# Source one-hots of a run in one VectorE comparison, with ScalarE left to take out sums

## The diff under test

DVE makes all four `hot_src` of a run in one `tensor_tensor` comparison of 128 by 4 by 125 elements, ahead of the run's four `hot_key`; both of its inputs are copies in 16 bits (`src_low16`, `col_iota16`), the source's one read with a step of 0 along the 125 columns. `hot_src` has two sets of four, taken in turn by run. ACT makes no `hot_src`; it only takes out sums. PE finds its set by a register.

```diff
-                hot_src = q("hot_src", [128, RUN, P + 1], BF16)
+                hot_src = q("hot_src", [128, 2 * RUN, P + 1], BF16)
+                iota16 = q("col_iota16", [128, P], FP16)
+                src16 = q("src_low16", [128, CHUNKS_PAD], FP16)
...
+                def half_of(run):
+                    return nc.s_assert_within(run & 1, 0, 1, skip_runtime_bounds_check_because="it is one bit")
...
+                    nc.vector.tensor_copy(iota16[:], col_iota[:, 0:P]).then_inc(prepared, 1)
+                    nc.vector.tensor_copy(src16[:], src_low[:]).then_inc(prepared, 1)
...
                                     dve.wait_ge(hot_used, n * RUN + (j + 1))
-                                    if j < RUN - 1:
-                                        nc.vector.tensor_scalar(hot_src[:, j, 0:P], col_iota[:, 0:P],
-                                                                src_low[:, ds(chunk, 1)], None, ALU.is_equal)
+                                    if j == 0:
+                                        nc.vector.tensor_tensor(
+                                            hot_src[:, ds(half_of(n) * RUN, RUN), 0:P],
+                                            src16[:, ds(chunk, RUN)].unsqueeze(2).to_broadcast([128, RUN, P]),
+                                            iota16[:].unsqueeze(1).to_broadcast([128, RUN, P]), ALU.is_equal)
...
+                                    sources = hot_src[:, ds(half_of(before + i) * RUN + j, 1), :].rearrange("p a c -> p (a c)")
                                     pe.wait_ge(hot_ready, (before + i) * RUN + (j + 1))
-                                    if j == RUN - 1:
-                                        pe.wait_ge(act_hot_ready, before + i + 2)
                                     for b, e in ((0, 512), (512, GW)):
-                                        last = nc.tensor.matmul(sums[:, b:e], hot_src[:, j, :], hot_key[:, j, b:e],
+                                        last = nc.tensor.matmul(sums[:, b:e], sources, hot_key[:, j, b:e],
                                                                 start=False, stop=True, skip_group_check=True)
...
-                    act.sem_inc(act_hot_ready, 1)
-                    make_sources(0)
-                    with act.Fori(0, T - 1) as tile:
+                    with act.Fori(0, T) as tile:
                         for k in range(TG):
-                            make_sources(tile * TG + k + 1)
                             _, _, _, upto = ranges_of(mybir.EngineType.Activation, tile * TG + k)
                             take_out(tile, k, upto)
...
```

More of the change, by code:

```diff
@@ L443, in graph_kernel @@
                 deg_sqrt = q("deg_sqrt", [P, T])
-                apart_sq = q("src_apart_sq", [128, P], BF16)
                 over = q("pair_over", [128, OWNERS])
@@ L454, in graph_kernel @@
                 hot_ready = sem("hot_ready")
-                squared = sem("src_squared")
-                act_hot_ready = sem("act_hot_ready")
                 hot_used = sem("hot_used")
@@ L488, in _ @@
                     nc.vector.memset(over_bias[:], -EXACT).then_inc(prepared, 1)
-                    dve.wait_ge(prepared, 3)
+                    nc.vector.tensor_copy(iota16[:], col_iota[:, 0:P]).then_inc(prepared, 1)
+                    nc.vector.tensor_copy(src16[:], src_low[:]).then_inc(prepared, 1)
+                    dve.wait_ge(prepared, 5)
                     with dve.Fori(0, T) as tile:
@@ L496, in _ @@
                                     chunk = nc.s_assert_within(
-                                        first + i * RUN + j, 0, CHUNKS_PAD - 1, skip_runtime_bounds_check_because=(
+                                        first + i * RUN + j, 0, CHUNKS_PAD - RUN + j, skip_runtime_bounds_check_because=(
                                             "a group's runs end with its last chunk, or a run after the first"))
@@ L547, in _ @@
                 def _(act):
-                    act.wait_ge(prepared, 3)
+                    act.wait_ge(prepared, 5)
                     act.sem_inc(group_out, TG)
@@ L551, in _ @@
                         act.sem_inc(stored[k], 16)
[L553 to L567, removed]
                     def take_out(tile, k, upto):
```

## What the kernel has to compute

```python
edge_index = jnp.stack([src, dst])      # 2 x 100000, dst sorted
...
loops = jnp.arange(n, dtype=edge_index.dtype)
src = jnp.concatenate([edge_index[0], loops])
dst = jnp.concatenate([edge_index[1], loops])
deg = jax.ops.segment_sum(jnp.ones_like(dst, jnp.float32), dst, num_segments=n)
dinv = jnp.where(deg > 0, jax.lax.rsqrt(deg), 0.0)
norm = dinv[src] * dinv[dst]
...
msg = norm[:, None] * hw[src]
return jax.ops.segment_sum(msg, dst, num_segments=n) + b
```

## Where the time went without the edit

| what | value |
| --- | --- |
| time, median of 3 runs | 5385.42 us (5384.58 to 5389.1) |
| profiled execution: its time, its span | 5389.11 us, 5387.4 us |
| one-hot matmuls of the build, first and last start | 78.9 us, 681.9 us |
| DVE busy in the stretch 78 to 684 us | 545.77 of 606 us |
| PE, ACT busy in the same stretch | 490.77 us, 388.94 us |
| granted clock of TensorE in the same stretch | 1.00 |
| `hot_key` comparisons (L504) | 1104, 462.3 us busy |
| `hot_src` comparisons on DVE (L502) | 828, 212.1 us busy |
| squares and relus on ACT (L561, L565), one each a run | 276 and 276, 110.5 us and 110.8 us busy |
| taking sums out on ACT (L574, L577) | 125 and 125, 98.0 us and 85.3 us busy |
| DVE over the whole span | 2387.3 us busy, 44% |

### One profiled run, no edit

One profiled execution on the slowest core, in us unless ns is written; L12 is line 12 of the kernel. 1 busy time (PEld: TensorE's weight loads), 2 busy tenths in 40 slices (PEclk: granted clock), 3 DMA queues, 4 the chain that ended last, 5 costly groups with the idle time before them and its releaser, 6 DMA issues. The chain is left out here.

```text
span 5387.4 us, 92692 instructions
## 1 busy us (share of the span) xinstructions
PE 4038.7 (75%) x24382; PEld 2929.6 (54%) x24433; DVE 2387.3 (44%) x6349; ACT 1467.4 (27%) x3183; POOL 580.8 (11%) x667
## 2 busy tenths in 40 slices
PE   4888754997899896544628288089897889979999
PEld 1444433664785883323416155079793349947776
DVE  6988878887102111731405021520304555633333
ACT  2566714775101003000102032020000014423333
POOL 1000002000000000045362701000002110000000
PEclk9999956877898999656759599589998989979999
DMA  2111211222340430010101111344240000010000
GB/s 90 45 69 74 95 30 47 86 90 70 143 150 28 166 138 3 8 37 12 40 8 38 11 46 38 114 163 159 107 178 30 0 0 1 0 23 12 12 12 24
DMA packets 134062, 322.83 MB, mean 60 GB/s; under 512 B 47723, under 2 KB 85135, under 8 KB 119466
## 3 DMA queue, kind: packets, MB, share of 16 engines
q1 hardware_dynamic: 117742, 300.20, 15.9%
q0 software_dynamic: 14000, 10.47, 1.3%
q10 hardware_dynamic: 2224, 11.01, 0.5%
HBM read 246.14 MB, written 76.96 MB: 60 GB/s over the span
## 5 line engine op out<-in xcount | busy, mean ns | idle before, releaser
L504 DVE TENSOR_SCALAR hot_key<-col_iota,edge_key,neg_group 128x625 bf16<-128x625 int16 x1104 | 462.3, 441 | 0.0
L539 PE MATMUL ps<-hot_key,hot_src 128*126 128x512 bf16 (+1 forms) x2208 | 431.7, 314 | 40.4 <-DVE hot_key L504 10.5
L2169 POOL DMA_INDIRECT fetched<-node_table,src_idx x384 | 387.4, 1009 | 124.0 <-issue 124.0
L1326 PE MATMUL ps<-gnn_u_thirds,near 125*128 125x256 bf16 x3000 | 335.6, 275 | 23.0 <-issue 23.0
L539 PEld LDWEIGHTS ps<-hot_key,hot_src 128*126 128x126 bf16 x2208 | 213.2, 135 | 250.3 <-DVE hot_key L504 172.0
L1326 PEld LDWEIGHTS ps<-gnn_u_thirds,near 125*128 125x128 bf16 x3000 | 330.1, 141 | 26.8 <-issue 24.7
L2274 PE MATMUL ps<-xnT,ew 128*128 (+2 forms) x640 | 203.3, 474 | 171.4 <-issue 133.1
L2274 PEld LDWEIGHTS ps<-xnT,ew 128*128 128x128 f32 x640 | 129.9, 209 | 239.0 <-issue 159.9
L2308 PE MATMUL ps<-table_thirds,src_hot 125*128 125x168 bf16 x1536 | 136.1, 247 | 156.6 <-issue 146.0
L502 DVE TENSOR_SCALAR hot_src<-col_iota,src_low 128x125 bf16<-128x125 int16 x828 | 212.1, 256 | 58.9 <-PE ps L539 50.0
L2776 PE MATMUL ps<-prod,v_apart 125*99 125x512 f32 x416 | 201.4, 641 | 40.6 <-DVE prod L2654 40.6
(11 more groups left out here) (535 smaller groups left out, 7149.6 us busy)
## 6 DMA issues: line engine op xcount, KB each, us to landing
near<-adjacency SPq DMA_DIRECT2D x80, 1562.5 KB, 6.5
adjacency<-counts SPq DMA_DIRECT2D x125, 312.5 KB, 2.2
own_in<-own_rows SPq DMA_DIRECT2D x34, 512.0 KB, 3.9
expert_rows<-rows_y SPq DMA_DIRECT2D x100, 125.0 KB
pair_in<-high_rows SPq DMA_DIRECT2D x34, 256.0 KB, 4.8
pair_in<-low_rows SPq DMA_DIRECT2D x34, 256.0 KB, 5.5
agg0a_adj<-adjacency SPq DMA_DIRECT2D x5, 1562.5 KB
spare<-adjacency SPq DMA_DIRECT2D x5, 1562.5 KB, 9.6
```

Of the source, the lines that this page charges most:

```text
L504: nc.vector.tensor_scalar(hot_key[:, j, :], col_iota[:], edge_key[:, ds(chunk, 1)], neg_group[:, ds(group, 1)], ALU.subtract, ALU.is_equal ...
L539: last = nc.tensor.matmul(sums[:, b:e], hot_src[:, j, :], hot_key[:, j, b:e], start=False, stop=True, skip_group_check=True)
L1326: last = nc.tensor.matmul(ps[:, j, 0:width], lead_tiles[BUF[j]][:, k, :], parts.thirds[:, k, i, :], start=(k == 0 and i == 0), stop=(k == ...
L2169: pool.indirect_dma_start(out=fetched[:, q, j, :], out_offset=None, in_=node_table, in_offset=bass.IndirectOffsetOnAxis(ap=src_idx[:, q, j ...
```

## A guess before measuring

DVE was taken to set the build's pace: longer runs lose about 30 us, copies at the start about 1, and edges of groups give back about 60, so about 28 us less: 5357 us, range 5315 to 5392 us.

## Timing with the edit

Change in run time: +1.3%.

The changed kernel takes 5455.21 us (median of 6 runs, 5454.27 to 5457.47) against 5385.9 us before (6 runs, 5382.04 to 5389.37): 1.0129 times, 95% interval 1.0116 to 1.0142, so 69 us slower. The profiled execution of after has a span of 5452.2 us.

A forecast was written before the change was run, and what follows sets the result against it.

The forecast's parts named there:

- A run would take 2.01 us, set by DVE's durations: Build, inside a group: 4 x 0.355 + 0.59 = 2.01 us a run, 0.11 us more; 276 runs lose about 30 us.
- 0.59 was estimated: Build, wide comparison of 500 elements: 693 ns of the nearest row less 90 ns, about 0.59 us.
- Some 60 us would come back at the edges of groups: Build, edges of groups: with ACT free at once, about 60 of the 82 us there come back.
- the two waits at the edges: Build, edges of groups: PE waits 62.8 us for ACT's sums, and DVE then waits 50.0 us for PE.
- 0.16 us a group for registers: Build, edges of 125 groups: loading a group's registers stays, about 0.16 us each, 20 us of the 82.
- The wide comparison gains nothing from its 16-bit types: Build, wide comparison: no gain expected from 16-bit types, one input having step 0; twice the rate would gain some 70 us.
- About 1 us for the copies at the start: Start: the two small copies cost about 1 us.
- The strongest way to the other side: Build: edge idle is PE's and DVE's register work and stays; 30 us more, 5416 us; slower by over 0.2%: chance 0.12.

## Looking back

### Why the prediction was wrong

The prediction was 5357 us, 28 us faster; measured were 5455.2 us, 69 us slower. So the change came out 97 us worse than forecast: 46 us are a wait that the prediction did not price and 53 us are time at the edges of groups that it expected back and that did not come; the other terms together were some 2 us better than forecast.

**The main cause of the measured outcome is a wait that the change left in its old place.** The comparison of four chunks stood behind the wait for PE's use of the first chunk of the run before, although its two sets of buffers allow a whole run more. That closed a loop of DVE, PE and DVE: 2.16 us a run inside a group, where DVE alone needs 2.00, and 2.68 us from a group's first run to its second, where PE has first to start the group and which take 2.03 us without the wait. With that wait alone set to what the two sets need, the kernel took 5408.2 us: 47 of the 69 us are this wait. The second runs of groups carry it: they lose 65 us by it and the later runs 6, while the first runs are 25 us better.

Point by point:

- *A run would take 2.01 us, set by DVE's durations.* This is the step that failed first. The sum of the durations was right, as the run takes 2.00 us once the loop is open, and the wide comparison gives way after 0.60 us, where 0.59 was estimated. What was missing is the second bound: the prediction added up one engine and didn't follow the chain from the comparison through PE back to its own wait. The kernel before has the same chain with a comparison of 0.16 us in place of the 0.60, about 0.44 us shorter and below its 1.90 us of DVE work, so inside a long group its trace showed nothing of it; where PE started a group, the second run was 0.24 us late there already. Nor did the prediction count register instructions: 0.39 us lie between PE's release and the wide comparison, and 0.22 us between a run's first finished key and PE's load, 0.13 to 0.15 us for the next two chunks, where in the kernel before a chunk inside a run took 0.04 us. Holding the same comparison until PE had used the second chunk made a run at full clock 2.44 us long, which shows that the wait sets the length.
- *Some 60 us would come back at the edges of groups, since ACT is free.* This step failed too, and by more: net 7 us came back, wait apart. With ACT freed and small comparisons kept, the build gave back 24 us. The prediction took the two waits at the edges, 62.8 us of PE for ACT's sums and 50.0 us of DVE for PE, as one chain and left 0.16 us a group for registers. The first wait only covered PE's own register work: with ACT free, PE stands idle at the same place for 68.5 us by its own sequencer, the part that works its register, branch and wait instructions. And DVE's own load of a group's ranges takes 0.34 us or more and the register instructions behind it 0.56 us, 0.73 us with the wide comparison; two more such loads made the build 77 us longer. In the changed kernel with the loosened wait, the first run of each of 124 groups starts 0.52 us late on average, 65 us in all. That time runs through DVE's load and registers, but at 77 of the 124 edges they in turn start with PE's use of a chunk; how much a faster start of PE alone would save was not tried.
- *The wide comparison gains nothing from its 16-bit types.* Right: 682 ns for 500 elements, against 693 ns for 512 in 32 bits. The Trainium skill agrees: "Vector Engine (DVE) Microarchitecture Reference", section 5.1 "Performance modes", says that on trn2 a two-source operation on 2-byte operands, one of which reads the same element 16 times, ran at the plain rate; here the element is read 125 times. By its section 5.2 (1.0417 ns a column and about 75 ns) 500 columns would cost an estimated 596 ns; the trace has 0.60 us from start to start.
- *About 1 us for the copies at the start.* Right in size: DVE's first source comparison starts 1.2 us later, and the first key comparison 1.6 us, as the wider comparison stands ahead of it.
- *The strongest way to the other side was 5416 us, the edges staying while each run gets longer.* That is nearly what the kernel with the loosened wait does, 5408 us. The changed kernel goes beyond it by the wait, which no rival of the prediction held. That 5408 us lies so near is partly luck: it needs the 24 us from ACT's freedom and the 20 us of longer register work nearly to cancel.

The sum over the stretch of the comparisons in the build: DVE's own work 276 x (2.00 - 1.90) = +28 us; the edges net -7 us, where ACT's freedom gives back 24 and the first runs of groups lose 0.165 x 124 = 20 against the kernel with small comparisons, which the longer register work (0.73 against 0.56 us) would explain (some 3 us this split doesn't place); the wait +46 us (669.5 against 623.7); together +67 us, and 1.6 us at the start. What a cheaper load of the ranges would save was not tried.

### What to carry to other kernels

When several buffer sets are added, look at every wait ahead of the writer and ask which set it guards: a second set is worth nothing behind a wait for the first. Price a loop as well as an engine: go from the wait through the other engine back to it, with register instructions on both sides, and take the longer of loop and engine. Before a wait is counted as gain, ask what the waiting engine would do in that time anyway: here PE's wait for ACT hid register work of its own. And don't believe the named releaser of an idle gap at the top of a dynamic loop (one whose bounds are read into registers) until the other engine's release is seen to come last; here the same label stood on gaps that ended with the engine's own register loads and instructions.

### What the runs showed of the hardware

A load of registers from SBUF took DVE's sequencer 0.34 to 0.36 us at most groups (117 of 125 in the kernel before, 75 of 125 in the changed kernel with the loosened wait) and up to 0.70 us at the others; why some are longer is open. Three in a row didn't overlap (0.37 us apart). Each register instruction took 0.04 to 0.14 us, and at the edges of groups the next vector instruction began only after the last of them.

With a change in the build TensorE's clock came out otherwise in a stage long behind it. The kernel in which ACT was freed but each chunk kept its small source comparison on DVE was 12 us behind the kernel before at 4400 us and 54 us behind at 4550 us, in a stage that the change doesn't touch. The same work in two windows of each, the kernel before first:

```profile
4400.00:4450.00 50.00, 35.57 (x155) 25.85 (x154) 22.68 (x71) 10.96 (x32) 6.84 (x19) 0.74 0.00 1
4450.00:4500.00 50.00, 50.00 (x443) 50.00 (x442) 29.66 (x88) 21.16 (x36) 1.92 (x6) 0.92 0.01 2
```

and the kernel with ACT freed, from 12 us later in its span:

```profile
4412.00:4462.00 50.00, 35.22 (x153) 25.61 (x152) 22.68 (x71) 10.94 (x32) 6.80 (x19) 0.74 0.00 1
4462.00:4512.00 50.00, 50.00 (x250) 50.00 (x250) 14.83 (x44) 12.16 (x21) 1.27 (x4) 0.50 0.00 1
4512.00:4562.00 50.00, 50.00 (x266) 50.00 (x266) 20.43 (x61) 12.50 (x22) 1.27 (x4) 0.54 0.00 1
4562.00:4612.00 50.00, 50.00 (x481) 50.00 (x479) 31.46 (x94) 23.17 (x40) 2.79 (x9) 1.00 0.00 0
```

PE did the same before it and was busy all the time in it, yet the granted clock stayed at the lower level, 1.2 GHz, for nearly 100 us more and cost 42 us: the records of the clock have the lower level for 122.9 us on end there, against 34.1 us in the kernel before. The four runs of that kernel lie within 5441.15 and 5446.39 us, so this seems to come with the kernel and not with one run, though only one of them has a trace. The Trainium skill, "TensorE: Matmul & The Clock Gate", part 1, says that the clock is either 1.2 or 2.4 GHz and follows how busy PE has been. The two levels agree with these rows. That the clock follows how busy PE has been does not show in the two windows at 0.50 and 0.54, where PE was busy for 50.00 of 50 us, and why it rose so late here stays open. What is safe to take from it is that a total can hold tens of microseconds which the change under test did not make, and that the stage has to be compared by itself.
